# The first two pairs of a conditional residual kernel in another order

**Profile.** How to read it: one execution, slowest core, us unless ns; L and a number is a source line. 1 busy time by engine, 2 the same in 40 slices (tenths; PEclk the granted TensorE clock), 3 DMA queues, 4 the chain that set the end, 5 groups by cost and what they waited for, 6 DMA issues and landing times.

```text
span 1579.9 us, 35024 instructions
## 1 busy us (share of the span) xinstructions
PE 1555.8 (98%) x9692; PEld 1409.3 (89%) x9692; DVE 988.1 (63%) x1758; ACT 741.4 (47%) x1756; POOL 268.1 (17%) x470
## 2 busy tenths in 40 slices
PE   8799999999999999999999999999999999999998
PEld 7589999999999999999999999999999999999997
DVE  6866666666566566666666666666665665656663
ACT  4444444444544444444445444444445444444443
POOL 2411111111111111111111111111111111111110
PEclk9999999999999999999999999999999999999999
DMA  6233333333333333333333333333333333333332
GB/s 221 74 124 118 127 122 119 115 131 122 114 123 127 115 125 121 120 125 122 121 117 126 124 117 127 123 119 117 130 122 114 123 128 114 124 121 120 127 122 84
DMA packets 95831, 192.92 MB, mean 122 GB/s; under 512 B 18714, under 2 KB 51892, under 8 KB 95820
## 3 DMA queue, kind: packets, MB, share of 16 engines
q1 hardware_dynamic: 95528, 192.66, 36.3%
q10 hardware_dynamic: 292, 0.13, 0.0%
HBM read 124.46 MB, written 68.27 MB: 122 GB/s over the span
## 4 chain that ended last, share of the span: by engine, by line
PE 96%; DVE 2%; DMA 1%; SPq 0%; issue 0%; ACT 0%; ACTq 0%; POOL 0%; DVEq 0%
PE bank L935 79%; PE bank L990 11%; PE bank L992 4%; PE bank L945 1%; PE bank L984 1%; DVE raw_left L714 0%; DMA a_raw<-at_dram 0%; DVE xs L714 0%; PE bank L1017 0%; DMA index<-adapter_dram 0%; DVE w_narrow L714 0%; DMA scratch_v<-raw_ab 0%; DMA n_raw<-w_dram 0%; DVE w_wide L714 0%; DVE kept L717 0%
## 5 line engine op out<-in xcount | busy, mean ns | idle before, releaser
L935 PE MATMUL bank<-w_narrow,xs 128*128 128x512 f32 x2268 | 569.0, 391 | 0.0
L935 PEld LDWEIGHTS bank<-w_narrow,xs 128*128 128x128 f32 x2268 | 422.7, 188 | 88.4
L935 PE MATMUL bank<-w_wide,xs 128*128 128x272 f32 x3024 | 397.6, 285 | 8.2 <-DVE xs L714 8.2
L935 PEld LDWEIGHTS bank<-w_wide,xs 128*128 128x128 f32 x3024 | 385.9, 189 | 13.6 <-DVE xs L714 8.6
L717 DVE TENSOR_TENSOR kept<-bank,kept 128x512 f32<-128x512 f32 x252 | 173.6, 689 | 184.4 <-PE bank L935 181.0
L478 ACT ACTIVATE g<-kept 128x512 fp32r<-128x512 f32 x189 | 119.6, 633 | 255.0 <-DVE kept L717 255.0
L990 PE MATMUL bank<-g,n_now 128*128 128x512 f32 x768 | 220.2, 394 | 0.6 <-DVE zt L717 0.6
L714 DVE TENSOR_TENSOR g<-kept,g 128x512 fp32r<-128x512 f32 x189 | 130.9, 693 | 126.9 <-ACT g L478 126.9
L935 PE MATMUL bank<-w_first,xs 128*128 128x288 f32 x1512 | 206.8, 288 | 0.0
L935 PEld LDWEIGHTS bank<-w_second,xs 128*128 128x128 f32 x1512 | 192.2, 188 | 5.2
L935 PEld LDWEIGHTS bank<-w_first,xs 128*128 128x128 f32 x1512 | 196.3, 188 | 0.1
(11 more groups left out here) (93 smaller groups left out, 1052.6 us busy)
## 6 DMA issues: line engine op xcount, KB each, us to landing
x_raw<-xt_dram SPq DMA_DIRECT2D x128, 512.0 KB, 3.3
out_dram<-o_sb SPq DMA_DIRECT2D x128, 512.0 KB, 2.7
b_now<-scratch_b SPq DMA_DIRECT2D x512, 64.0 KB
n_raw<-w_dram SPq DMA_DIRECT2D x128, 64.0 KB, 1.9
a_raw<-at_dram SPq DMA_DIRECT2D x126, 64.0 KB, 2.3
raw<-wt_dram SPq DMA_DIRECT2D x4, 512.0 KB, 9.4
b_now<-scratch_v SPq DMA_DIRECT2D x128, 12.0 KB
zt<-scratch_bias SPq DMA_DIRECT2D x128, 1.5 KB
```

The lines of the kernel that those rows point to most:

```text
L935: last = nc.tensor.matmul(to, xs[:, i, a, k, :], moving, start=(FIRST[i] and k == 0 and n == 0), stop=(k == KC - 1 and n == 2), skip_group ...
```

**Old kernel.**

| | before |
|---|---|
| time, median of 3 runs | 1582.21 us (1582.18 to 1583.1) |
| the profiled execution's own time | 1581.66 us |
| its span in the profile | 1579.9 us |
| TensorE matmul busy | 1555.8 us (98%) |
| VectorE busy | 988.1 us (63%) |
| ScalarE busy | 741.4 us (47%) |
| GpSimd busy | 268.1 us (17%) |
| mean granted clock of TensorE | 0.995 |

**Computes.**

```python
# x: (128, 128, 1024); subjects, adapter_idx: (128,)
w, b = weights[subjects], bias[subjects]            # (128, 128, 128), (128, 128)
x = x + einsum('bct,bcd->bdt', x, w) + b[:, :, None]

H = einsum('btd,od->bto', x, W)                     # W: (1024, 1024)
xa = einsum('btd,brd->btr', x, A[adapter_idx])      # rank 16
delta = einsum('btr,bor->bto', xa, Bm[adapter_idx]) * scalings[adapter_idx][:, None, None]
x = x + H + delta
```

**Modification.** It reorders work of the first two pairs. The adapter list is now the first DMA of SyncE, and the two slices of A are loaded by SyncE behind the first chunk of B11 (before, ScalarE issued them); the subject list follows B11. ScalarE's first instruction is a copy that waits for no load. T4' moves from GpSimd to VectorE. VectorE makes T1 first, splits T1 ahead of B's low part, makes T3 and T2 early, and takes the splits of x 4, 5 and 6 of the second pair ahead of Z. ScalarE takes T2's split ahead of C22, and T3's between the two Zs. The load of x into E_ waits for the sums and the split of block 3 only, in every pair. The column sums of B22 come one product earlier, and two outputs of the first pair come later in the second pair's products.

```diff
--- before.py
+++ after.py
@@ -121,7 +121,7 @@
         SINGLE = {Y: psum[2][:, 0, :], W: psum[2][:, 1, :]}
         OUT = psum[3]
 
-        index_loaded = sem("index_loaded")
+        index_loaded = [sem(f"index_loaded{i}") for i in range(2)]
         x_loaded = [sem(f"x_loaded{p}") for p in range(2)]
         a_loaded = sem("a_loaded")
         n_loaded = sem("n_loaded")
@@ -147,6 +147,7 @@
         bias_lo = sem("bias_lo")
         a_reduced = sem("a_reduced")
         ca_summed = sem("ca_summed")
+        ca_cleared = sem("ca_cleared")
         ca_copied = sem("ca_copied")
         ca_spread = sem("ca_spread")
         b_scaled = sem("b_scaled")
@@ -298,16 +299,25 @@
 
             def next_x(j, p):
 
-                sp.wait_ge(x_lo, N * (j - 1) + (N - 1 + p) - 3)
+                if p == E_:
+                    sp.wait_ge(s_ready, 4 * (j - 1))
+                    sp.wait_ge(x_lo, N * (j - 1) + 1)
+                else:
+                    sp.wait_ge(x_lo, N * (j - 1) + 4)
                 load_x(2 * j + p, p)
 
             def load_w(m):
                 rows, cols = {M_B11: (0, 0), M_B21: (KC, 0), M_B12: (0, HALF), M_B22: (KC, HALF)}[m]
                 for n, ks in enumerate(steps_of(m)):
+                    if m == M_B11 and n == 1:
+                        sp.wait_ge(index_loaded[1], 16)
+                        load_a(0)
                     sp.dma_start(SOURCE[m][:, ks, :], wt[rows + ks.start:rows + ks.stop, :, cols:cols + HALF].rearrange("k p o -> p k o")).then_inc(w_loaded[m][n], 16)
 
+            sp.dma_start(index[0:1, 1, :], adapter).then_inc(index_loaded[1], 16)
             load_x(0, E_)
             load_w(M_B11)
+            sp.dma_start(index[0:1, 0, :], subject).then_inc(index_loaded[0], 16)
             load_x(1, O_)
             load_w(M_B21)
             load_w(M_B12)
@@ -317,7 +327,7 @@
             for a in range(ADAPTERS):
                 sp.dma_start(s_col[RANK * a:RANK * (a + 1), :], scale[:, a:a + 1].to_broadcast([RANK, 1])).then_inc(s_loaded, 16)
             sp.dma_start(c12[0:SUBJECTS, 0:D], bias.rearrange("d s -> s d"), allow_slow_non_contiguous=True).then_inc(bias_loaded, 16)
-            sp.wait_ge(index_loaded, 32)
+            sp.wait_ge(index_loaded[0], 16)
             load_n(0)
 
             sp.wait_ge(x_lo, 3)
@@ -441,19 +451,11 @@
             nc.gpsimd.tensor_tensor(first_slots(LO), FIRST_RAW, plain(first_slots(HI)), ALU.subtract)
             nc.gpsimd.tensor_tensor(second_slot(LO), a_raw[:, 1], plain(second_slot(HI)), ALU.subtract).then_inc(a_lo, 1)
             first_low_late(0)
-            def make_t4(h):
-
-                pool.wait_ge(t_ready[1], h + 1)
-                nc.gpsimd.tensor_tensor(B21[:, 2 * h:2 * h + 2], B21[:, 2 * h:2 * h + 2], B11[:, 2 * h:2 * h + 2], ALU.subtract).then_inc(t_ready[3], 1)
-
-            pool.wait_ge(w_lo[M_B21], 2)
-            make_t4(0)
 
             pool.wait_ge(w_lo[M_B22], 2)
             pool.wait_ge(t_ready[1], 2)
             pool.wait_ge(t_ready[2], 2)
             nc.gpsimd.memset(plain(b_now[:, :, :]), 0.0).then_inc(b_cleared, 1)
-            make_t4(1)
             first_low_late(1)
             add_identity(1)
             low_n(1, 0)
@@ -579,13 +581,8 @@
                 copy(o_sb[:, p, HALF * h:HALF * (h + 1)], OUT[:, b, :]).then_inc(out_ready, 1)
 
 
-            act.dma_start(index[0:1, 0, :], subject).then_inc(index_loaded, 16)
-            act.dma_start(index[0:1, 1, :], adapter).then_inc(index_loaded, 16)
-            act.wait_ge(index_loaded, 32)
-            for p in range(2):
-                a = act.value_load(index[0:1, 1, p:p + 1], min_val=0, max_val=ADAPTERS - 1)
-                act.dma_start(a_raw[:, 2 * p:2 * p + 2].rearrange("p h k r -> p (h k r)"),
-                              at[:, bass.ds(a, 1)].rearrange("p a k r -> p (a k r)")).then_inc(a_loaded, 16)
+            act.wait_ge(cleared, 1)
+            copy(ca[:, :], plain(ones[:, 0:1])).then_inc(ca_cleared, 1)
             first_high_x(0, E_, 0)
             high_w(M_B11, (0,))
             act.wait_ge(a_loaded, 32)
@@ -609,11 +606,12 @@
             copy(quarters(g[:, C21, HI, :]), of_chain(Z)).then_inc(g_hi, 1)
             act.wait_ge(bias_loaded, 16)
             copy(rounded(c12[0:SUBJECTS, D:2 * D]), c12[0:SUBJECTS, 0:D]).then_inc(bias_hi, 1)
-            act.wait_ge(ca_summed, 1)
-            copy(ca[:, :], BANKS[X][:, 0, CA_COL:CA_COL + 1]).then_inc(ca_copied, 1)
+            high_w(M_T1)
             act.wait_ge(b_scaled, 1)
             copy(rounded(b_parts[:, HI, :]), raw_ab[:, :]).then_inc(b_hi, 1)
-            high_w(M_T1)
+            act.wait_ge(ca_summed, 1)
+            act.wait_ge(ca_cleared, 1)
+            copy(ca[:, :], BANKS[X][:, 0, CA_COL:CA_COL + 1]).then_inc(ca_copied, 1)
             high_n(0, 0)
             high_n(0, 1)
             high_a(1)
@@ -625,25 +623,25 @@
             copy(g[:, C12, HI, :], SINGLE[Y]).then_inc(g_hi, 1)
             act.wait_ge(v_summed, 1)
             copy(rounded(v_high), OUT[0:ADAPTERS, :, :].rearrange("a h n -> a (h n)")).then_inc(v_hi, 1)
-            act.wait_ge(done, 7)
-            copy(g[:, C22, HI, :], SINGLE[W]).then_inc(g_hi, 1)
             high_w(M_T2)
             high_x(1, 2)
             high_x(1, 3, 6)
+            act.wait_ge(done, 7)
+            copy(g[:, C22, HI, :], SINGLE[W]).then_inc(g_hi, 1)
+            high_x(1, 4, 5)
+            high_x(1, 5)
+            high_x(1, 6, N)
             high_z(0, E_)
+            high_w(M_T3)
             high_z(0, O_)
 
             def first_body():
 
                 act.wait_ge(v_kept, 48)
                 keep_s1(1)
-                high_w(M_T3)
-                high_x(1, 4, 5)
-                high_x(1, 5)
                 keep_s5(1)
                 high_w(M_T4)
                 first_high_late(1)
-                high_x(1, 6, N)
 
                 act.wait_ge(w_lo[M_T4], 2)
                 take_out(0, 0)
@@ -814,54 +812,57 @@
             dve.wait_ge(g_hi, 2)
             minus(y[:, O_, 3 * QUAD:STACK], BANKS[Z][:, 0, Q + RANK:Q + 2 * RANK], plain(y[:, O_, 0:RANK])).then_inc(y_lo, 1)
             minus(quarters(g[:, C21, LO, :]), of_chain(Z), quarters(plain(g[:, C21, HI, :]))).then_inc(g_lo, 1)
+
+            for h in range(2):
+                make_t(0, B11, B12, B11, h)
             dve.wait_ge(raw_a_loaded, 16)
             nc.vector.tensor_reduce(a_sums, raw_a.rearrange("p (a k r) -> p a r k", a=ADAPTERS, k=CHUNKS), AXIS.X, ALU.add).then_inc(a_reduced, 1)
             dve.wait_ge(raw_b_loaded, 16)
             dve.wait_ge(s_loaded, 16 * ADAPTERS)
             nc.vector.tensor_scalar(raw_ab[:, :], raw_ab[:, :], s_col[:, 0:1], None, ALU.mult).then_inc(b_scaled, 1)
-
+            low_w(M_T1)
+            dve.wait_ge(b_hi, 1)
+            minus(rounded(b_parts[:, LO, :]), raw_ab[:, :], b_parts[:, HI, :]).then_inc(b_lo, 1)
+            dve.wait_ge(w_lo[M_T1], 2)
+            dve.wait_ge(t_ready[0], 2)
             for h in range(2):
-                make_t(0, B11, B12, B11, h)
+                make_t(2, B12, B12, B22, h)
+            for h in range(2):
+                make_t(1, B11, B22, B11, h)
             dve.wait_ge(bias_hi, 1)
             minus(rounded(c12[0:SUBJECTS, 2 * D:3 * D]), c12[0:SUBJECTS, 0:D], c12[0:SUBJECTS, D:2 * D]).then_inc(bias_lo, 1)
-            dve.wait_ge(b_hi, 1)
-            minus(rounded(b_parts[:, LO, :]), raw_ab[:, :], b_parts[:, HI, :]).then_inc(b_lo, 1)
             dve.wait_ge(ca_copied, 1)
             dve.wait_ge(masked, 5)
             nc.vector.tensor_scalar(ca_diag[:, 0:ADAPTERS], ca_diag[:, 0:ADAPTERS], ca[:, 0:1], None, ALU.mult).then_inc(ca_spread, 1)
-            low_w(M_T1)
             sum12(1)
             low_x(1, 0)
             low_x(1, 1)
-            for h in range(2):
-                dve.wait_ge(w_lo[M_T1], 2)
-                make_t(1, B11, B22, B11, h)
-            dve.wait_ge(t_ready[0], 2)
-            for h in range(2):
-                make_t(2, B12, B12, B22, h)
             dve.wait_ge(g_hi, 3)
             minus(g[:, C12, LO, :], SINGLE[Y], plain(g[:, C12, HI, :])).then_inc(g_lo, 1)
             dve.wait_ge(v_hi, 1)
             minus(rounded(v_low), OUT[0:ADAPTERS, :, :].rearrange("a h n -> a (h n)"), v_high).then_inc(v_lo, 1)
-            dve.wait_ge(g_hi, 4)
-            minus(g[:, C22, LO, :], SINGLE[W], plain(g[:, C22, HI, :])).then_inc(g_lo, 1)
             low_w(M_T2)
             low_x(1, 2)
             low_x(1, 3)
+            dve.wait_ge(t_ready[1], 2)
+            for h in range(2):
+                make_t(3, B21, B21, B11, h)
+            dve.wait_ge(g_hi, 4)
+            minus(g[:, C22, LO, :], SINGLE[W], plain(g[:, C22, HI, :])).then_inc(g_lo, 1)
             sum34(1)
+            low_x(1, 4)
+            low_x(1, 5)
+            low_x(1, 6)
             low_z(0, E_)
+            low_w(M_T3)
             dve.wait_ge(z_lo, 1)
             low_z(0, O_)
 
             def first_body():
 
-                low_w(M_T3)
-                low_x(1, 4)
```

(11 more changed lines are left out.)

**Predicted.** TensorE was taken to set the end, with gain only in the first 90 us: 8.6 us from the late product's earlier release (72.5, not 81.09) plus 0.6 for slow products, so 1582.2 - 9.2 = 1573.0 us, range 1568.0 to 1578.0.

**Outcome.** Run time stayed within half a per cent, down by 0.21%.

| | before | after |
|---|---|---|
| time, median | 1582.51 us (1581.67 to 1583.17, 10 runs) | 1579.55 us (1576.83 to 1581.84, 10 runs) |
| ratio | | 0.9979, 95% interval 0.9971 to 0.9988 |
| span of the profiled execution | 1579.9 us | 1577.9 us |
| its own time | 1581.66 us | 1579.95 us |

What follows compares the result with a forecast made beforehand.

Steps and rivals of the forecast that it cites:

- Start: First pairs: A lands near 7.5 us, first product near 8.6 instead of 12.82; about 4.5 us of gain.
- V's low part: After T2 and T3 on VectorE: ends near 45.3 us instead of 50.69, by the start's 4.5 and nearly 1 more.
- x's issue 12.0 us behind V's low part: Third pair's x: its issue hangs on SyncE's first-pair loads of B, ending 12.0 us after V's low part.
- 8.29 us of VectorE from x to the late product: Third pair's x, once landed: 8.29 us on VectorE until TensorE's product is released, at 72.5 in place of 81.09.
- The strongest other way: T4' and three x splits (some 4.4 us) precede Z on VectorE; TensorE waits, ending near 1586 us; chance slower 0.04.
- The slow products behind the long wait: Behind TensorE's 8.16 us wait: 12 products take 2.98 us; a shorter wait may spare the slowness, 0.6 us.

**Why the prediction was right on the start and wrong on the sum.**

The change made the kernel faster by 3.0 us (ratio 0.9979, interval 0.9971 to 0.9988); 9.2 us were forecast, with 1568 to 1578 us as the range. The main cause of the missing gain: the change put the bias's low part behind T3 and T2 on VectorE, SyncE stores the bias ahead of B, and ScalarE may not go on before B's stores have landed. Behind that, the second pair's last product (the late product from here on: TensorE stands longest ahead of it) hung on the loads of w for the second pair, which stand on SyncE behind loads of A that have to wait. With B's stores put ahead of the bias's the kernel took 1575.44 us, with the loads of w put ahead of those of A 1575.04, with both 1570.91, against 1579.55 for the change alone.

- **Start: right, with some luck.** The prediction put the first product near 8.6 us and the gain there at 4.5 us. The first product started at 8.11 in place of 12.82, and the first product with B21 at 16.83 in place of 21.16, 4.3 us earlier. Between these two TensorE stood 1.74 us for a chunk of W^T and for x, against 0.17 before; its granted clock made up for that, 1.00 (the 2.4 GHz level) behind a stand of 1.68 us, where before, behind 5.51 us, it had been 0.50 (the 1.2 GHz level) for the first 1.9 us and 0.74 over the whole stretch. The prediction counted the chunks and not the clock.
- **V's low part: the first step that failed.** It was to end near 45.3 us, 4.5 us earlier for the start and nearly 1 more because T3 on VectorE would no longer collide with T4' on GpSimd; it ended at 49.91. The estimate followed VectorE's own queue. V's high part comes from ScalarE, which first has to split block 1 of x into the place where B's parts are staged, and so waits for the store of B. The store was issued at 36.34 before and at 40.74 after, although B's low part itself was ready at 34.1: SyncE stood for the bias's low part, at 39.6 now. ScalarE stood 13.7 us, to 46.65, against 1.99 before:

```profile
36.34 0.84 SPq L334 DMA_DIRECT2D scratch_b<-xs  x2
...
40.34 0.63 ACT L478 ACTIVATE xs<-s_raw 128x512 fp32r<-128x512 f32 x1 [1.99 <-DMA scratch_b<-xs]
```

With only the two groups of stores swapped they were issued at 33.80, V's low part ended at 43.70, and 4.1 us came back; with the bias's low part and the scaling by A's sums put back ahead of T3 and T2, 3.1 us. Not all of the missing 4.6 us is the order: in two other profiles with the same program up to there (Z moved ahead, w moved ahead) V's low part ended at 47.10 and 48.12, so 1.8 to 2.8 us of it differ from execution to execution. Beside those two the swap brought 3.4 to 4.4 us, as the medians have it.
- **x's issue 12.0 us behind V's low part: right.** The loads of B ended 11.8 us behind it (61.73 less 49.91), and x's issue followed directly; x was in use at 67.96, 4.8 us earlier than before. That this is 6.12 us behind its issue, where the sum had 6.15 for the landing, is chance: the two loads landed after 3.3 and 4.1 us, and VectorE, busy with other work, came to x later without standing for it.
- **8.29 us of VectorE from x to the late product: the second step that failed.** It took 11.15 us (67.96 to 79.11). The term was read from the trace of before as VectorE's own work, with x as its release. In it lies a wait for ScalarE, which works in order and takes the split of w ahead of Y and C11. VectorE stood 3.9 us for that after, against 0.6 before. The trace of before had it: its chain that ended last goes through w, not x (first three lines: start, length, what), and ScalarE, and then VectorE, stood for that (last two, from the timeline):

```profile
71.25 2.39 DMA n_raw<-w_dram
73.64 0.07 issue
73.71 0.90 POOL n_raw L414
```

```profile
74.64 0.31 ACT L478 ACTIVATE n_now<-n_raw 128x128 fp32r<-128x128 f32 x1 [0.48 <-POOL n_raw L414]
...
76.57 0.17 DVE L714 TENSOR_TENSOR y<-bank,y 128x16 fp32r<-128x16 f32 x1 [0.56 <-ACT g L478]
```

w landed at 73.64 there and x at 72.80, so w came last, and an earlier x alone brings nothing on this path as long as w stays. On SyncE the loads of w stand behind x's issue and the loads of A: with x issued 4.8 us earlier, SyncE stood 3.3 us for the late low part of A, to 66.0, and w came only 1.55 us earlier (72.09), the late product 2.0. With w ahead of A, w landed by 65.2 and the late product started at 74.95 in place of 79.11. The whole stretch from the end of V's low part to the late product shows it: the sum had 27.2 us for it; it took 30.5 before, 29.2 after, 29.2 to 30.2 in three kernels that left w behind A (B's stores first, the bias's low part back, Z first), and 26.8 in both that moved it.

- **The strongest other way: seen, and not what cost the time.** It was that T4' and three splits of x, ahead of Z on VectorE, make TensorE wait for Z. TensorE did stand 2.2 and 0.6 us there. With Z ahead of the sums and splits these waits went and the time stayed (1579.25 us): the wait ahead of the late product grew to 6.1 us. With B's stores and w both moved, though, the chain that ended last runs through TensorE, and these 2.8 us lie on it; what Z's place is worth then was not tested.
- **The slow products behind the long wait: right in kind, small.** The granted clock was 0.73 over the stretch from 80 to 90 us before, and 0.83 after; the 12 matmuls behind the wait took 2.98 us and then 2.15. The 30 behind those took 4.30 and then 4.68, so some 0.45 us of it stayed, beside the 0.6 that the prediction added.

The Trainium skill, Perfetto Trace Analysis, section Optimization Strategy, has the reader look at an engine's gap for the semaphore it waits on and the instruction that will update it. The trace agrees, and here the step has to be taken again and again: the gap's row names VectorE, and four steps behind it (ScalarE, GpSimd, the load of w, SyncE behind the loads of A) lies what could be moved, worth 4.5 us.

**What to carry to other kernels.**

When a wait is to be shortened, look for whatever lands within a microsecond of the event that the wait's row names, and follow the chain of waits past it: the one that lands last caps the gain. When work moves back on one engine, list who waits for its semaphore, and what that engine's queue holds behind the wait; here a small operation (0.27 us) of no urgency held two stores that ScalarE needed, and swapping two groups of stores on SyncE was worth about as much as the whole change (4.1 us beside 3.0). Waits that lie one behind the other on the chain that ends last are worth about their sum (4.1 and 4.5 gave 8.6 us). A wait that is not on that chain, like that for Z, is worth nothing until the others are gone; then look at the chain anew.

**What the hardware showed that was not expected.**

GpSimd and VectorE held each other up in two ways from one order of the program. In the profile of the change GpSimd's two subtractions for w took 2.57 us, and VectorE's work beside them was slowed; a small scaling took 1.81 us beside GpSimd's memset of 1.80:

```profile
31.86 2.57 POOL L428 TENSOR_TENSOR n_now<-n_raw,n_now 128x128 fp32r<-128x128 f32 x2 [3.63 <-ACT n_now L480]
...
34.03 2.88 DVE L712 TENSOR_TENSOR raw_left<-raw_left,raw 128x1024 f32<-128x1024 f32 x2
...
39.55 1.80 POOL L458 MEMSET b_now<- 128x2048 f32 x1 [1.19 <-issue]
39.56 1.81 DVE L836 TENSOR_SCALAR ca_diag<-ca_diag,ca 128x8 f32<-128x8 f32 x1
```

In the profile of the kernel with w ahead of A, whose program is the same up to there, GpSimd stood until VectorE had done T3 and T2, and VectorE ran at its own pace; in the other four experiments' profiles GpSimd's two took 8.03 or 8.04 us as well:

```profile
31.92 8.03 POOL L428 TENSOR_TENSOR n_now<-n_raw,n_now 128x128 fp32r<-128x128 f32 x2 [3.63 <-ACT n_now L480]
...
33.81 2.36 DVE L712 TENSOR_TENSOR raw_left<-raw_left,raw 128x1024 f32<-128x1024 f32 x2
...
38.83 0.21 DVE L836 TENSOR_SCALAR ca_diag<-ca_diag,ca 128x8 f32<-128x8 f32 x1
```

The Trainium skill, SBUF — State Buffer, section SBUF: two separate sides, states that the two engines share a pair of ports as an exclusive lock, also where a VectorE operation has two inputs in SBUF and the GpSimd operation reads SBUF, as the subtractions here do; it goes to whichever starts first, for the whole instruction, and the other is blocked. The traces agree for the subtractions: the longer of GpSimd's two took 6.84 us where VectorE ran at its own pace, and 1.44 where it was slowed. Why the scaling took 0.21 or 1.81 us, the latter beside a memset, was not tested.

The two stores of B, from their first issue to the end of the wait for them, took between 4.0 us (39.86 to 43.84, with Z first) and 5.9 us (40.74 to 46.65, with the change alone). In the change that time lies on the chain, and its 10 runs spread over 5.0 us, where the three sets of the kernel before (9 to 15 runs) spread over 1.5 to 2.8 and the 5 runs with both alterations over 1.7. That the store and the lock make the spread was not tested; with only B's stores put first, where ScalarE did not stand for them, 5 runs still spread over 3.6.
